# Layer 2's attention columns in matmuls of their own, ahead of the features

### Which function is being tuned?

```python
def _gat_layer(h, W, attn_l, attn_r, bias, src, dst):
    feat = (h @ W.T).reshape(-1, H, HID)
    el = jnp.einsum('nhd,hd->nh', feat, attn_l)
    er = jnp.einsum('nhd,hd->nh', feat, attn_r)
    e = jax.nn.leaky_relu(el[src] + er[dst], NEG_SLOPE)
    m = jax.ops.segment_max(e, dst, num_segments=N)
    ex = jnp.exp(e - m[dst])
    den = jax.ops.segment_sum(ex, dst, num_segments=N)
    a = ex / jnp.maximum(den[dst], 1e-09)
    out = jax.ops.segment_sum(a[:, :, None] * feat[src], dst, num_segments=N)
    out = out + bias.reshape(1, H, HID)
    return jax.nn.relu(out).reshape(-1, H * HID)
```

### What was edited?

The 8 attention columns of a node tile are also computed by two matmuls of their own, into a corner of the step's `p_part` bank, from step 22 of the last batch but one on, four or five steps after the node chunk is complete; the last five tiles follow after the last step. VectorE copies the 8 columns to `er_next`, which holds all 49 tiles, and the scatters take them from there. `features` still computes and stores all 264 columns in the last batch. ScalarE's rectifying begins in the last batch but one.

Steps t count from the start of the last batch but one (0 to 63; 64 is behind the last). The new matmuls have 12 tiles at t = 22 to 31, 32 tiles at t = 34 to 63 and 5 tiles at 64; the features keep their steps, 33 to 64.

```diff
--- before.py
+++ after.py
@@ -63,6 +63,11 @@
 def known_below(j, n):
 
     return isinstance(j, int) and j < n
+
+
+def known(j, n):
+
+    return isinstance(j, int) and j == n
 
 
 def a_tile(j):
@@ -686,14 +691,17 @@
     return -(-(E - N + P * (j + 1)) // P)
 
 
+LAST_TWO = ET - 2 * TPB
+
 RECTIFIED_AT = {}
 for _m in range(len(NODE_CHUNKS)):
-    _s = max(0, complete_after(4 * _m + 3) + 3 - (ET - TPB))
-    RECTIFIED_AT.setdefault(min(_s, TPB), []).append(_m)
-FEATURES_AT = {t: [] for t in range(TPB + 1)}
+    RECTIFIED_AT.setdefault(min(max(0, complete_after(4 * _m + 3) + 3 - LAST_TWO), 2 * TPB), []).append(_m)
+ER_AT = {t: [] for t in range(2 * TPB + 1)}
+FEATURES_AT = {t: [] for t in range(2 * TPB + 1)}
 for _j in range(NT):
-    _s = max(max(0, complete_after(4 * (_j // 4) + 3) + 4 - (ET - TPB)), 1 + 5 * _j // 7)
-    FEATURES_AT[min(_s, TPB)].append(_j)
+    _s = complete_after(4 * (_j // 4) + 3) + 4 + _j % 4 // 2 - LAST_TWO
+    ER_AT[min(_s, 2 * TPB)].append(_j)
+    FEATURES_AT[min(max(_s, TPB + 1 + 5 * _j // 7), 2 * TPB)].append(_j)
 
 
 def edges(c, layer):
@@ -773,9 +781,18 @@
             fe = [sb(f"fe_next{i}", [P, ROW]) for i in range(HELD_FE)]
             start_i = sb("start_next", [P, NT], I32)
             p_fe = [p_e, p_carry, p_w[0]]
+            er_next = sb("er_next", [P, NT, 2 * HEADS])
+
+            def p_er(bank, u):
+                return p_part[bank][:, 2 * P + 2 * HEADS * u:2 * P + 2 * HEADS * (u + 1)]
+            er_done, er_ready = sems(nc, ctx, "er2_done", "er2_ready")
+
+            def step_of(b, s):
+
+                return (b - NB + 2) * TPB + s if isinstance(b, int) and b >= NB - 2 else None
             h_ready, start_ready, fe_done, fe_ready = sems(nc, ctx, "h_ready", "start2_ready", "fe2_done", "fe2_ready")
             stored = sems(nc, ctx, *(f"fe2_stored{i}" for i in range(HELD_FE)))
-            scattered = sems(nc, ctx, *(f"er2_scattered{i}" for i in range(HELD_FE)))
+            (scattered,) = sems(nc, ctx, "er2_scattered")
 
         if layer == 1:
             (bias_in,) = sems(nc, ctx, "bias_in")
@@ -905,13 +922,12 @@
                     pool.wait_ge(start_ready, 1)
                     for j in range(NT):
                         n = TAIL if j == NT - 1 else P
-                        pool.wait_ge(fe_ready, j + 1)
+                        pool.wait_ge(er_ready, j + 1)
                         pool.nop(nofuse=True)
                         nc.gpsimd.indirect_dma_start(
                             out=d["er_start2"], out_offset=bass.IndirectOffsetOnAxis(ap=start_i[0:n, j:j + 1], axis=0),
-                            in_=fe[j % HELD_FE][0:n, D + HEADS:ROW], in_offset=None).then_inc(scattered[j % HELD_FE], 16)
-                    for r in range(HELD_FE):
-                        pool.wait_ge(scattered[r], 16 * len(range(r, NT, HELD_FE)))
+                            in_=er_next[0:n, j, HEADS:2 * HEADS], in_offset=None).then_inc(scattered, 16)
+                    pool.wait_ge(scattered, 16 * NT)
 
             @block.vector
             def _(dve):
@@ -920,9 +936,12 @@
                 def features(j):
                     if j >= HELD_FE:
                         dve.wait_ge(stored[j % HELD_FE], 16 * (j // HELD_FE))
-                        dve.wait_ge(scattered[j % HELD_FE], 16 * (j // HELD_FE))
                     dve.wait_ge(fe_done, j + 1)
                     V.tensor_copy(fe[j % HELD_FE][:], p_fe[j % 3][:, 0:ROW]).then_inc(fe_ready, 1)
+
+                def right_terms(js, bank):
+                    for u, j in enumerate(js):
+                        V.tensor_copy(er_next[:, j, :], p_er(bank, u)).then_inc(er_ready, 1)
 
                 def slice_weights():
 
@@ -1102,6 +1121,8 @@
                 def fix(i, q, s, at):
                     dve.wait_ge(copied, i + RING + 1)
                     dve.wait_ge(fixed, i + RING)
+                    if layer == 1 and isinstance(i, int) and i >= LAST_TWO:
+                        right_terms(ER_AT[i - LAST_TWO], s % RING)
                     for a in range(2):
                         col = c.acc[:, a, bass.ds(at, 1)]
                         o = V.scalar_tensor_tensor(out=col, in0=col, scalar=fades[q][:, a, s:s + 1],
@@ -1145,15 +1166,19 @@
                             fix(old + 1, of[0], of[1] + 1, at[u + 1])
                         for step in steps.get(2 * p + 1, ()):
                             step()
-                        if layer == 1 and not ahead:
-                            for j in FEATURES_AT.get(2 * p - 2, []) + FEATURES_AT.get(2 * p - 1, []):
+                        t = step_of(b, 2 * p - 2) if layer == 1 else None
+                        if t is not None:
+                            for j in FEATURES_AT.get(t, []) + FEATURES_AT.get(t + 1, []):
                                 features(j)
                     if not ahead:
                         at = bases(ET - 2, 2)
                         fix(ET - 2, q, TPB - 2, at[0])
                         fix(ET - 1, q, TPB - 1, at[1])
                         if layer == 1:
-                            for t in range(TPB - 2, TPB + 1):
+                            for t in range(2 * TPB - 2, 2 * TPB + 1):
+                                if t == 2 * TPB:
+                                    dve.wait_ge(er_done, 1)
+                                    right_terms(ER_AT[t], 0)
                                 for j in FEATURES_AT[t]:
                                     features(j)
 
@@ -1267,8 +1292,8 @@
                             if r % 8 == 0:
                                 nodes = own_numbers(k + 1, r)
                             load_own(r, nodes[r % 8])
-                        if layer == 1 and not ahead:
-                            for m in RECTIFIED_AT.get(s, ()):
+                        if layer == 1 and step_of(b, s) is not None:
+                            for m in RECTIFIED_AT.get(step_of(b, s), ()):
                                 rectify(m)
 
                 act.sem_inc(copied, RING)
@@ -1287,7 +1312,7 @@
                 batch(PAIRS - 1, 0, True)
                 batch(PAIRS - 1, 1, False)
                 if layer == 1:
-                    for m in RECTIFIED_AT[TPB]:
+                    for m in RECTIFIED_AT.get(2 * TPB, ()):
                         rectify(m)
 
             @block.tensor
@@ -1309,6 +1334,15 @@
                         m = M(p_part[3][:], ones[:], c.wc[:, k, :], start=k == 0, stop=k == 1)
                     m.then_inc(slice_p, 1)
 
+                def right_terms(js, bank):
+                    m = None
+                    for u, j in enumerate(js):
+                        pe.wait_ge(h_ready, j // 4 + 1)
+                        for k in range(2):
+                            m = M(p_er(bank, u), c.acc[:, k, j * P:(j + 1) * P], c.gext2[:, k, D:ROW], start=k == 0,
+                                  stop=k == 1)
+                    return m
+
                 def features(j):
                     pe.wait_ge(h_ready, j // 4 + 1)
                     if j < 3:
@@ -1372,14 +1406,16 @@
                         pe.wait_ge(copied, i + 1)
                         pe.wait_ge(fixed, i + 1)
                         at = slot(q, s // 2)
+                        if layer == 1 and step_of(b, s) is not None:
+                            right_terms(ER_AT[step_of(b, s)], s % RING)
                         for a in range(2):
                             m = M(p_part[s % RING][:, a * P:(a + 1) * P], scaled[:, at, s % 2, a * P:(a + 1) * P],
                                   window[:, at, s % 2, :], start=True, stop=True)
                         m.then_inc(mm_done, 1)
                         if s in steps:
                             steps[s]()
-                        if layer == 1 and not ahead:
-                            for j in FEATURES_AT.get(s, ()):
+                        if layer == 1 and step_of(b, s) is not None:
+                            for j in FEATURES_AT.get(step_of(b, s), ()):
                                 features(j)
 
                 pe.sem_inc(mm_done, HELD)
@@ -1394,7 +1430,9 @@
                 batch(NB - 2, 0, True)
                 batch(NB - 1, 1, False)
                 if layer == 1:
-                    for j in FEATURES_AT[TPB]:
+                    pe.wait_ge(fixed, ET + RING)
+                    right_terms(ER_AT[2 * TPB], 0).then_inc(er_done, 1)
+                    for j in FEATURES_AT[2 * TPB]:
                         features(j)
```

### What did one profiled run look like?

How to read it: one execution, slowest core, us unless ns; L and a number is a source line. 1 busy time by engine, 2 the same in 40 slices (tenths; PEclk the granted TensorE clock), 3 DMA queues, 4 the chain that set the end, 5 groups by cost and what they waited for, 6 DMA issues and landing times. The chain is left out here.

```text
span 3029.0 us, 70009 instructions
## 1 busy us (share of the span) xinstructions
PE 2180.6 (72%) x10990; PEld 1788.1 (59%) x10990; DVE 2175.2 (72%) x8175; ACT 1043.6 (34%) x2748; POOL 1850.0 (61%) x1956
## 2 busy tenths in 40 slices
PE   7999991566666666666693566666666666679999
PEld 4666661455666565565672455555665655656668
DVE  6777774677777777777763677777877777777742
ACT  3555550233333333333340233333333333344420
POOL 2222226777777777777657777777777777514433
PEclk9999996777777777777795777777777777789999
DMA  4111114444444444444325444444444444312214
GB/s 146 46 46 44 43 43 130 115 114 115 114 115 114 115 115 114 114 115 114 94 81 155 115 114 114 115 114 115 114 114 114 115 115 115 85 56 64 65 32 141
DMA packets 173162, 304.43 MB, mean 101 GB/s; under 512 B 47361, under 2 KB 116509, under 8 KB 172302
## 3 DMA queue, kind: packets, MB, share of 16 engines
q0 software_dynamic: 83616, 225.28, 28.0%
q1 hardware_dynamic: 85374, 74.33, 8.1%
q10 hardware_dynamic: 3824, 1.74, 0.2%
HBM read 268.09 MB, written 33.08 MB: 99 GB/s over the span
## 5 line engine op out<-in xcount | busy, mean ns | idle before, releaser
L900 POOL DMA_INDIRECT rows<-table,idx_now x1638 | 1556.5, 950 | 499.3 <-issue 466.1
L1376 PE MATMUL p_part<-window,scaled 128*128 128x128 f32 x6656 | 1231.9, 350 | 223.3 <-DVE scaled L1097 161.3
L1376 PEld LDWEIGHTS p_part<-window,scaled 128*128 128x128 f32 x6656 | 1105.9, 253 | 313.3 <-ACT acc L1258 200.6
L1258 ACT ACTIVATE acc<-p_part 128x254 f32 x1664 | 638.4, 384 | 1254.9 <-PE p_part L1376 1010.5
L1097 DVE TENSOR_TENSOR scaled<-rows,p_w 128x512 f32<-128x512 f32 x832 | 565.9, 680 | 55.1 <-ACT fades L1227 54.9
L1107 DVE SCALAR_TENSOR_TENSOR acc<-acc,fades,p_part 128x1 f32 x3328 | 559.5, 209 | 50.8 <-ACT acc L1258 34.5
L1093 DVE TENSOR_TENSOR window<-p_w,rel 128x256 f32<-128x256 f32 x832 | 349.5, 420 | 126.5 <-PE p_part L1376 68.7
L464 POOL DMA_INDIRECT er_start<-fe,start_i x49 | 48.9, 999 | 308.0 <-DVE fe L549 308.0
L1327 PE MATMUL p_e<-ident,el 128*128 128x128 f32 x52 | 20.0, 385 | 239.1 <-ACT el L1217 239.1
L638 PE MATMUL p_z<-w1a,xnT 128*128 128x512 f32 x392 | 186.7, 599 | 0.5 <-ACT xnT L584 0.5
L655 PE MATMUL p_fe<-fused,yT 128*128 128x264 f32 x784 | 182.6, 386 | 2.6 <-ACT yT L599 2.6
(11 more groups left out here) (299 smaller groups left out, 2576.4 us busy)
## 6 DMA issues: line engine op xcount, KB each, us to landing
own_rows<-table SPq DMA_DIRECT2D x2496, 1.0 KB
rows<-table,idx_now POOLq DMA_INDIRECT x1638
own_rows<-table ACTq DMA_DIRECT2D x832, 1.0 KB
table<-fe SPq DMA_DIRECT2D x49, 132.0 KB, 1.8
table<-fe_next SPq DMA_DIRECT2D x49, 132.0 KB, 1.9
x_rows<-xm SPq DMA_DIRECT2D x49, 128.0 KB, 1.7
x<-x_rows SPq DMA_DIRECT2D x49, 128.0 KB, 2.2
x<-in_x SPq DMA_DIRECT2D x48, 128.0 KB, 2.1
```

Source lines behind the costliest of these rows:

```text
L900: nc.gpsimd.indirect_dma_start(out=rows[q][:, s, :], out_offset=None, in_=d[f"table{layer}"], in_offset=bass.IndirectOffsetOnAxis(ap=idx_n ...
L1258: A(c.acc[:, :, bass.ds(at[s % 8] + 1, P - 1)], p_part[s % RING][:, 0:2 * P].rearrange("p (a n) -> p a n", a=2)[:, :, 1:P], ACT.Copy).then ...
L1376: m = M(p_part[s % RING][:, a * P:(a + 1) * P], scaled[:, at, s % 2, a * P:(a + 1) * P], window[:, at, s % 2, :], start=True, stop=True)
```

### What were the times without the change?

| what | value |
|---|---|
| median of 3 runs (lowest to highest) | 3032.67 us (3028.91 to 3034.83) |
| the profiled execution's time, and its span | 3030.83 us, 3029.0 us |
| mean granted TensorE clock | 0.816 of full speed |
| busy: TensorE (PE), its weight loads (PEld) | 2180.6 us (72%), 1788.1 us (59%) |
| busy: VectorE (DVE), ScalarE (ACT), GpSimd (POOL) | 2175.2 us (72%), 1043.6 us (34%), 1850.0 us (61%) |

### What happened to the run time?

Change in run time: +1.2%.

| | median (lowest to highest) | ratio to the kernel before, 95% interval |
|---|---|---|
| before | 3031.18 us (3028.91 to 3034.83) | |
| after | 3067.18 us (3059.56 to 3067.5) | 1.0117 (1.0105 to 1.013) |

What follows compares the result with a forecast made beforehand. The prediction took TensorE, full at the end of layer 1, to pace the batch. Its terms 12 + 3 + 1 - 5 gave 11 us more, 3043 us, 8 times in 10 between 3034 and 3051.

Steps and rivals of the forecast that it cites:

- 12 us for the pairs from the last batch on: Layer 1, last batch and after: TensorE runs 37 tiles' added pairs at an estimated 0.33 us each, 12 us more.
- 3 for the last batch but one: Layer 1, last batch but one: 12 pairs, with their VectorE copies in each step's chain, cost some 3 us.
- 1 for waits: Early pairs wait for ScalarE's rectified columns, which now come just before them: 1 us more.
- 5 back at the end: End of layer 1: all but five tiles' scatters are issued before the last batch ends, so about 5 us come back.
- A tile's pair was put at 0.33 us: TensorE: a tile's two 8-column matmuls take three quarters of a scatter tile's 0.44 us, an estimate of 0.33 us.
- The other side: Pairs hide almost wholly under feature matmuls, the last batch but one has room: layer 1 ends some 2.5 us earlier, 3030 us.

Runs made afterwards that it cites:

- second measurement: The changed kernel run once more, unaltered, against the kernel before on the same chip: 3063.46 us, ratio 1.0103 (1.0086 to 1.012).

### Why was the prediction wrong in size and right in direction?

**The side was right, and so was the reason for it.** The prediction said slower, since the change adds matmuls where TensorE paces the kernel and takes none away. It is slower, by 36 us (3067.18 against 3031.18), and by 31.8 us in a second measurement. The main cause is TensorE time of the added matmuls, a pair for each of the 49 tiles: from step 12 of layer 1's last batch but one to the last feature copy TensorE was busy 110.2 us in place of 78.2, 28.9 us of them in the pairs. With one matmul in place of two for each tile, and all else kept, 16.2 us came back in that stretch, and the kernel took 3044.79 us.

**What failed is the size of the terms.** The forecast was 12 us for the pairs from the last batch on, 3 for the last batch but one, 1 for waits, and 5 back at the end: 11 us more, 3043 us, with a range to 3051. In the traces that stretch and the end of the layer behind it grew by 33.8 us: TensorE was busy 32.0 us longer where 12 + 3 were forecast, idle 5.6 us longer where 1 was, and the end gave back 3.7 us in place of 5. So 17 of the 23 us that the forecast lacked are busy time of TensorE, and the steps that failed are the price of a pair and the clock of the place where twelve of them stand.

**A tile's pair was put at 0.33 us, three quarters of a scatter tile (two matmuls with 128 columns) with the same weight loads.** At the full clock it took 0.43 us (five tiles in 2.15 us), the same as a scatter tile's 0.44 us, though it moves 8 columns and the scatter tile 128. The scatter tile's price, which the prediction had as the bound, was the value; the discount for few columns was wrong. That the weight loads set this price is a reading: half of the matmuls took half of the time (14.5 us in place of 28.9), and from 128 columns to 8 it did not fall, while the 264 columns of a feature tile took 0.90 us for the same four records; no run changed the weights' own columns. The Trainium skill, "TensorE: Matmul & The Clock Gate", section "LDWEIGHTS (loading the stationary operand)", lets a load's time go by the columns of the weights alone; for 128 of them its formula gives, as an estimate, 107 ns. The trace agrees at the full clock with 2.15 us / 20 = 0.108 us a record; at half clock a record took 1.70 us / 8 = 0.21 us, and there the measurement decides. For the 37 pairs from the last batch on, 0.43 us each makes 16 us where 12 were forecast.

**The last batch but one was to cost 3 us more; from its step 12 to the first feature copy it grew by 13.4 us, from 28.68 to 42.12.** Three us for twelve pairs is 0.25 us each, less than the 0.33 that the prediction itself had for one, with no row behind it, and the clock there was left out. There the pairs ran at half clock: two tiles took 1.70 us, 0.85 us a tile, so twelve tiles 10 us. The granted clock in that part was 0.50 against 0.69 before, so the scatter matmuls beside them ran slower too. Of the 13.4 us, 12.4 are busy time of TensorE (34.55 us in place of 22.13). With no pair in that batch, all 44 in the last one, that part took 25.89 us and the kernel 3056.43 us.

**The waits for the rectified tiles were to cost 1 us, again with no row behind it.** A pair is placed one or two steps behind the step in which ScalarE rectifies its tile, and ahead of that step's scatter matmuls. TensorE took them in that order, so it stood still until the rectifying ended: eight waits, 11.6 us, against which other waits fell away, so that its idle time grew by 5.6 us. With the pairs of 40 tiles two steps later, and the same work, this wait fell to 2.1 us, TensorE's idle time by 9.0 us and its busy time, at a higher clock, by 5.3 us; the kernel took 3049.84 us. That ScalarE now rectifies earlier costs nothing by itself: with that part of the change alone the kernel took 3030.15 us, ratio 1.0003 (0.9993 to 1.0013).

**The gain at the end was put at 5 us; it was 3.7 us.** From VectorE's last copy to layer 2 it took 8.83 us before and 5.11 after. The scatters still end the layer, where the last store was to end it; they no longer trail the last copy by 4.65 us but by 0.96, since all but five were issued before the batch ended. This was the only saving, and it does not hang on where the pairs stand: the last part took 5.1 to 5.2 us in every run with the pairs.

**The other side**, that the short pairs hide under the feature matmuls, did not happen: a pair takes as much of TensorE's time as a scatter tile. Even with later pairs and half of their matmuls left out the kernel was slower by 0.14% (0.05 to 0.24).

**What stays open.** Why the clock was lower. From step 12 of the last batch but one to the first feature copy it was 0.50 and, in the second trace, 0.56 with the change, 0.60 with half the pairs, 0.67 with later pairs, 0.62 with both, 0.69 with all but three tiles' pairs moved behind that part, 0.66 with the early rectifying and no pairs, and 0.69 before. It was lowest where both the pairs and the waits stood, but the order is not clean, and no run separates the two. Outside the stretch the time from layer 2's start to the end was 1427.8 us before, 1424.1 and 1429.0 us in two traces of the change: it varies by a few us, more than the 2 us by which the growth of the stretch and that of the medians differ.

### What carries over to other kernels?

Splitting a few columns off a matmul that shares its weights is not cheap: where the moving side is short, count the matmuls and not their columns (8 cost here what 128 did), and price them at the clock of the place where they will stand. In an in-order queue a consumer put right behind its producer's step holds up all that comes after it; two steps of distance gave back 14 us here, and the end of the layer stayed as short. Before paying for an earlier start, look at how long the tail is that it can shorten: here 5 us stood against 49 added pairs.

### What was not expected of the hardware?

An fp32 matmul pair with 8 moving columns takes as long on TensorE as one with 128: 0.43 against 0.44 us a tile at the full clock. And adding work to TensorE did not raise its clock: from step 12 of the last batch but one to the first feature copy it was busy 82% of the time (34.55 of 42.12 us) against 77% (22.13 of 28.68), yet the granted clock was 0.50 in place of 0.69. Part of that larger share is the lower clock itself, at which the same matmuls take longer.
